# FFN1 as three float32r products, squares in two buffers and a new order of steps in a vision-transformer kernel

**Profiler page.** One profiled execution on the slowest core, in us unless ns is written; L12 is line 12 of the kernel. 1 busy time (PEld: TensorE's weight loads), 2 busy tenths in 40 slices (PEclk: granted clock), 3 DMA queues, 4 the chain that ended last, 5 costly groups with the idle time before them and its releaser, 6 DMA issues.

```text
span 2391.2 us, 53159 instructions
## 1 busy us (share of the span) xinstructions
PE 2179.2 (91%) x17024; PEld 1421.4 (59%) x17024; DVE 1952.8 (82%) x7229; ACT 1509.0 (63%) x4001; POOL 1237.0 (52%) x2372
## 2 busy tenths in 40 slices
PE   4789999999999999999999999999999999999886
PEld 2456666666666666666666666666666666666554
DVE  3577888888888888888888888888888888888863
ACT  2467666666766666776666676666667666667552
POOL 2345455555555555545555655555564555565431
PEclk7679999999999999999999999999999999999988
DMA  3211222111122211122211112221121222111100
GB/s 116 72 52 48 65 69 69 49 53 60 49 69 70 66 50 46 56 62 70 70 55 47 59 49 70 70 69 49 51 61 49 70 70 59 47 55 49 49 9 14
DMA packets 73475, 138.08 MB, mean 58 GB/s; under 512 B 14064, under 2 KB 64240, under 8 KB 68848
## 3 DMA queue, kind: packets, MB, share of 16 engines
q1 hardware_dynamic: 73200, 134.69, 18.5%
HBM read 43.07 MB, written 12.91 MB: 23 GB/s over the span
## 4 chain that ended last, share of the span: by engine, by line
PE 59%; DVE 29%; issue 7%; ACT 4%; POOL 1%; ACTq 0%; DVEq 0%; POOLq 0%
PE bankD L573 15%; PE bankD L467 8%; PE bankD L425 6%; DVE p L813 6%; DVE cn L846 4%; PE bankD L584 3%; DVE bankS L802 3%; DVE th L789 3%; PE bankD L475 3%; PE bankS L502 3%; PE bankT L525 3%; PE bankT L523 2%; PE bankD L457 2%; PE bankD L564 2%; DVE cn L851 2%
## 5 line engine op out<-in xcount | busy, mean ns | idle before, releaser
L813 DVE TENSOR_TENSOR p<-p 128x266 f16<-128x266 f32 x1024 | 553.6, 546 | 146.8 <-ACT p L701 141.1
L693 ACT ACTIVATE p<-bankT 128x266 f32<-128x266 f32 x1024 | 397.4, 388 | 402.8 <-PE bankT L525 313.5
L701 ACT ACTIVATE p<-p 128x266 f16<-128x266 f32 x1024 | 423.6, 420 | 52.2 <-PE bankO L546 39.5
L802 DVE CUSTOM_DVE_ANT_0 bankS<-bankS,rowmask 128x197 f32<-128x197 f32 x1024 | 408.0, 398 | 0.0
L573 PE MATMUL bankD<-l2T,wfc 128*128 128x394 f32 x1024 | 394.6, 509 | 0.6 <-issue 0.6
L584 PE MATMUL bankD<-hs,wproj 128*128 128x394 f32 x1024 | 393.7, 508 | 0.0
L940 POOL TENSOR_TENSOR hs<-rr 128x394 f32<-128x394 f32 x256 | 220.0, 864 | 268.4 <-ACT rr L713 268.4
L425 PE MATMUL bankD<-x_sb,wtok 128*128 128x392 f32 x768 | 292.8, 506 | 8.3 <-DMA btok<-b_tok 8.3
L798 DVE CUSTOM_DVE_ANT_0 bankS<-bankS,rowmask 69x69 f32<-69x69 f32 x1024 | 232.5, 227 | 71.9 <-PE bankS L502 68.5
L525 PE MATMUL bankT<-keymask,eyeb 128*128 128x197 bf16 x1024 | 258.6, 253 | 0.0
L523 PE MATMUL bankT<-qst,kst 99*128 99x197 bf16 x1024 | 257.3, 251 | 0.0
(11 more groups left out here) (109 smaller groups left out, 5725.4 us busy)
## 6 DMA issues: line engine op xcount, KB each, us to landing
qst<-part SPq DMA_DIRECT2D x192, 197.0 KB, 3.2
kst<-part SPq DMA_DIRECT2D x192, 197.0 KB, 3.0
x_sb<-x_t SPq DMA_DIRECT2D x32, 1176.0 KB, 5.4
out_t<-cn SPq DMA_DIRECT2D x32, 394.0 KB, 3.0
qst<-mp SPq DMA_DIRECT2D x192, 6.2 KB, 1.9
wfc<-w_fc SPq DMA_DIRECT2D x1, 1024.0 KB, 7.7
wproj<-w_proj SPq DMA_DIRECT2D x1, 1024.0 KB, 9.7
wtok<-w_tok SPq DMA_DIRECT2D x1, 768.0 KB, 4.1
```

What stands on the lines that cost most here:

```text
L693: act.activation(p32[:, n % 2, :], psum_of("st", n, p)[:, 0:PCOLS], ACT.Exp).then_inc(free_of("st", n, p), 1)
L701: act.activation(p1[:, n % 2, 0:PCOLS], p32[:, n % 2, :], ACT.Copy).then_inc(s_p1, 1)
L802: dve.tensor_tensor_reduce(out=tail, in0=tail, in1=rowmask[:, TAIL:PCOLS], scale=1.0, scalar=2 * NEG, op0=ALU.add, op1=ALU.max, accum_out= ...
L813: dve.tensor_tensor(p2[:, n % 2, 0:PCOLS], p32[:, n % 2, :], p1[:, n % 2, 0:PCOLS], ALU.subtract).then_inc(s_p2, 1)
```

**Old kernel.**

| | before |
|---|---|
| median of 3 runs | 2392.65 us |
| profiled execution, its own time | 2393.18 us |
| its span | 2391.2 us |
| TensorE matmul busy | 2179.2 us (91%) |
| VectorE busy | 1952.8 us (82%) |
| ScalarE busy | 1509.0 us (63%) |
| GpSimd busy | 1237.0 us (52%) |
| mean granted TensorE clock | 0.971 of full speed |

**Task.**

```python
q, k, v = (silu(x @ W.T) for W in (Wq, Wk, Wv))      # 16 heads of 16 features
scores = (q/(|q|+EPS)) @ (k/(|k|+EPS)).T * |q|*sq * |k|*sk     # causal mask, softmax, @ v, @ Wo.T
h = jnp.square(jax.nn.relu(jnp.einsum('bsd,fd->bsf', x, W_fc)))     # 256 -> 1024
y = jnp.einsum('bsf,df->bsd', h, W_proj)                            # 1024 -> 256
# five steps of mem = 0.9*mem + y - reset; output = spikes / 5
```

**Patch.**

- FFN1's weights and its input are held as an upper half (rounded to float32r) and a lower half (the remainder, float32r). A group of FFN1 is now six float32r matmuls (upper x upper, upper x lower, lower x upper, for two halves of the contraction) instead of two float32 ones.
- ScalarE writes the upper half of the input; a new VectorE step (`back2_rest`) subtracts it from PSUM for the lower half. GpSimd splits the weights once (`split_w`), from a copy that is loaded into `hs` in pieces of 256 columns.
- silu of q and k is written in place of tanh (`s2` is gone); the norm's small tiles move from `th` to the tile of `v2`, with waits for it.
- The squares of q and k have two buffers instead of four, and the norm matmul is four steps instead of one.
- Nearly every number of STEPS_AT is new.

```diff
-    "square": (-18.718, -18.047, -17.125, -16.153),
-    "norm_mm": (-15.836,),
+    "square": (-19.304, -17.747, -17.682, -15.719),
+    "norm_mm": (-18.077, -17.653, -17.612, -16.592),
+    "split_w": (9.596, 26.007),
...
-        "back2": ("D", [("back2_mm", m, "back2_out", m) for m in range(2)]),
+        "back2": ("D", [("back2_mm", m, "back2_rest", m) for m in range(2)]),
...
-        wfc = sb("wfc", [P, DC, FF])
+        wfcH = sb("wfcH", [P, DC, FF], F32R)
+        wfcL = sb("wfcL", [P, DC, FF], F32R)
...
-        s2 = sb("s2", [P, 4, T2])
-        sq = sb("sq", [P, 4, T2], F32R)
-        r2, nwr, rinv = (th[0:2 * HEADS, j, :] for j in range(3))
+        sq = sb("sq", [P, 2, T2], F32R)
...
-        v2 = sb("v2", [P, 4, D])
+        vflat = sb("vflat", [P, 3 * T2 + 2])
+        v2 = vflat[:, 0:4 * D].rearrange("p (t d) -> p t d", t=4)
+        r2, nwr, rinv = (vflat[0:2 * HEADS, j * T2:(j + 1) * T2] for j in range(3))
...
-            def norm(p, b, k):
-                pe.wait_ge(s_sq, 4 * (p + 1))
-                wait_free(pe, "norm", 0, p)
-                for c in range(4):
-                    mm = pe.matmul(psum_of("norm", 0, p)[:, 0:T2], hrows[:, c, :], sq[:, c, :], start=(c == 0), stop=(c == 3))
-                mm.then_inc(full_of("norm", 0, p), 1)
+            def norm(p, b, c):
+                pe.wait_ge(s_sq, 4 * p + c + 1)
+                if c == 0:
+                    wait_free(pe, "norm", 0, p)
+                mm = pe.matmul(psum_of("norm", 0, p)[:, 0:T2], hrows[:, c, :], sq[:, c % 2, :], start=(c == 0), stop=(c == 3))
...
                 for k in range(DC):
-                    mm = pe.matmul(psum_of("ffn1", f, p)[:, 0:T2], wfc[:, k, f * P:(f + 1) * P], l2T[:, k, :],
-                                   start=(k == 0), stop=(k == DC - 1))
+                    upper, lower = wfcH[:, k, f * P:(f + 1) * P], wfcL[:, k, f * P:(f + 1) * P]
+                    pe.matmul(y, upper, l2H[:, k, :], start=(k == 0), stop=False)
+                    pe.matmul(y, upper, l2L[:, k, :], start=False, stop=False)
+                    mm = pe.matmul(y, lower, l2H[:, k, :], start=False, stop=(k == DC - 1))
...
             def silu_v(p, b, t):
                 r = ROWS[t % 2]
+                if t == 0:
+                    dve.wait_ge(s_rn, 12 * (p + 1))
...
+            def back2_rest(p, b, m):
+                dve.wait_ge(s_l2, 2 * p + m + 1)
+                dve.tensor_tensor(l2L[:, m, :], psum_of("back2", m, p)[:, 0:T2], l2H[:, m, :],
+                                  ALU.subtract).then_inc(free_of("back2", m, p), 1)
```

More of the change, by code:

```diff
@@ L97 @@
 STEPS_AT = {
[L98 to L109, removed]
@@ L110 @@
-    "silu_qk": (-21.024, -19.292, -17.810, -17.159),
-    "square": (-18.718, -18.047, -17.125, -16.153),
-    "norm_mm": (-15.836,),
[L113 to L144, removed]
[3 rows of a table removed]
-    "exp": (21.255, 22.352, 23.568, 26.455, 28.397, 28.945, 31.680, 32.348, 33.124, 33.598, 33.993, 35.352,
[12 rows of a table removed]
[L161 to L176, removed]
@@ L177 @@
-    "spikes": (85.116, 85.308, 85.433, 85.570, 86.124, 86.220, 88.460, 89.900, 89.956, 90.004, 90.505, 90.981),
-    "store": (99.672,),
+    "load_x": (-52.499,),
+    "embed_mm": (-34.564, -34.345, -33.349, -31.895, -30.033, -29.451),
+    "embed_out": (-30.503, -28.737),
+    "turn1_mm": (-28.431, -28.252),
+    "turn1_out": (-27.049, -26.693),
+    "stats1": (-27.992, -27.800),
+    "rstd1": (-29.250,),
+    "apply1": (-23.002, -22.986, -22.750, -22.707),
+    "back1_mm": (-22.967, -22.806),
@@ new lines @@
+    "back1_out": (-21.477, -21.270),
+    "qk_mm": (-21.475, -20.781, -19.951, -17.984),
+    "tanh_qk": (-20.684, -19.793, -18.877, -17.434),
+    "silu_qk": (-20.864, -19.932, -18.961, -17.651),
+    "square": (-19.304, -17.747, -17.682, -15.719),
+    "norm_mm": (-18.077, -17.653, -17.612, -16.592),
+    "split_w": (9.596, 26.007),
+    "norm_out": (-15.446,),
+    "over_norm": (-15.400, -14.892, -14.285, -13.654, -13.485, -11.593, -11.504, -11.313, -10.396, -9.856,
+        -8.038),
+    "recip": (-9.443,),
@@ new lines @@
+    "gate": (-5.140,),
+    "g_mm": (-8.645, -7.985, -7.154, -5.071),
+    "q_hat": (-8.873, -8.637, -7.311, -6.723),
+    "part0_q": (-9.145, -5.355, -1.922, -0.347),
+    "rest_q": (-6.374, -3.041, -2.526, 0.139),
+    "part1_q": (-3.286, -1.260, -1.251, 1.204),
+    "part2_q": (-4.365, -3.443, -1.544, -0.366),
+    "restack": (-15.604, -14.575, -11.851, -9.216, -7.313, -5.692, -2.412, -2.029, 0.993, 1.958, 7.414, 9.067),
+    "v_mm": (-9.371, -7.250, -3.338, -0.528),
+    "tanh_v": (-9.219, -7.115, -0.653, 1.715),
@@ new lines @@
+    "silu_v": (-8.735, -6.712, -0.149, 7.059),
+    "part0_v": (-5.514, -3.805, -0.238, 7.619),
+    "rest_v": (-4.716, -4.640, 8.517, 10.526),
+    "part1_v": (0.329, 15.461, 20.252, 21.589),
+    "part2_v": (13.812, 23.542, 24.573, 26.296),
+    "score": (3.771, 5.672, 6.036, 6.562, 7.073, 7.847, 8.530, 9.021, 9.061, 10.406, 10.433, 11.121, 13.213,
+        14.184, 14.563, 15.789, 16.874, 17.726, 17.790, 18.811, 20.649, 21.393, 22.020, 23.147, 25.173,
+        29.658, 29.787, 31.315, 31.511, 33.235, 33.802, 34.125),
@@ new lines @@
+    "smax": (5.282, 6.045, 6.959, 7.764, 8.147, 8.205, 9.251, 9.810, 10.086, 10.232, 12.317, 12.821, 13.743,
+        15.545, 16.128, 16.421, 17.803, 18.600, 18.780, 19.439, 21.730, 22.747, 22.760, 24.791, 28.464,
+        30.672, 31.114, 32.283, 32.307, 32.614, 32.807, 33.309),
+    "max_mm": (16.555, 34.903),
+    "max1": (17.944, 35.721),
+    "max_rest": (17.661, 33.972),
+    "max2": (19.577, 37.185),
+    "max3": (20.403, 32.181),
+    "max_rows": (13.723, 43.733),
[3 rows of a table added]
+    "exp": (20.968, 21.892, 23.229, 25.382, 27.924, 28.537, 31.683, 32.208, 33.348, 33.599, 34.004, 35.239,
[12 rows of a table added]
@@ new lines @@
+    "o_div": (29.716, 33.906, 39.154, 44.483, 44.732, 53.633, 57.250, 59.209),
+    "ot_mm": (52.567, 56.900),
+    "ot_out": (52.123, 56.673),
+    "wo_mm": (59.905, 60.878),
+    "residual": (59.913, 60.424),
+    "turn2_mm": (61.474, 61.634),
+    "turn2_out": (62.307, 62.518),
+    "stats2": (61.728, 62.129),
+    "rstd2": (62.765,),
+    "apply2": (66.044, 66.104, 66.277, 67.186),
+    "back2_mm": (67.309, 67.413),
+    "back2_out": (67.911, 68.183),
+    "back2_rest": (67.585, 67.692),
+    "ffn1_mm": (68.202, 68.724, 69.945, 70.833, 72.311, 72.791, 76.617, 78.534),
@@ L179 @@
+    "relu": (69.777, 69.808, 73.130, 73.945, 75.829, 77.030, 77.181, 80.374),
+    "square_relu": (68.295, 69.695, 71.076, 71.901, 73.196, 73.958, 76.046, 78.763),
+    "ffn2_mm": (80.445, 81.661, 82.447, 83.075, 84.919, 85.713, 86.402, 88.211),
+    "spikes": (84.481, 84.628, 85.178, 85.232, 85.400, 86.506, 87.805, 88.692, 89.192, 89.293, 89.957, 91.606),
+    "store": (107.476,),
 }
@@ L299, in program @@
         st2, mv2, nw2 = sb("st2", [P, 4, 6]), sb("mv2", [P, 4, 2]), sb("nw2", [P, 3, 4])
-        l2T = sb("l2T", [P, DC, T2])
+        l2H = sb("l2H", [P, DC, T2], F32R)
+        l2L = sb("l2L", [P, DC, T2], F32R)
         rr = sb("rr", [P, 2, T2])
@@ L306, in program @@
         hcolsf = hs[0:2 * HEADS, 4:8, 0:P]
-        keymaskf = hs[:, 0, P:2 * P]
+        keymaskf = cn[:, 0, 0:P]
+        wfcf = hs[:, :, P:P + 256]
         bank = {f: [psum(f"bank{f}{n}") for n in range(BANKS[f])] for f in BANKS}
@@ L327, in program @@
         s_rd, s_ot = sem("denominators_inverted"), sem("heads_divided")
-        s_hs = sem("ffn_hidden")
+        s_hs, s_l2 = sem("ffn_hidden"), sem("l2_upper_half")
+        s_wsplit, s_nm = sem("w_fc_split"), sem("norm_quarters")
         s_cn, s_ow, s_out = sem("count_steps"), sem("out_ready"), sem("out_stored")
@@ L337, in program @@
         weights = [(wqk[:, :, :], w_qk), (wv[:, :, :], w_v), (rowmask[:, :], row_mask), (wo[:, :, :], w_o),
-                   (wfc[:, :, :], w_fc), (wproj[:, :, :], w_proj)]
+                   (wfcf, w_fc.rearrange("p k (a c) -> p (k a) c", c=256)), (wproj[:, :, :], w_proj)]
         block = ctx.enter_context(nc.Block())
@@ L477, in v @@
                 mm.then_inc(full_of("v", t, p), 1)
-            def norm(p, b, k):
-                pe.wait_ge(s_sq, 4 * (p + 1))
-                wait_free(pe, "norm", 0, p)
-                for c in range(4):
-                    mm = pe.matmul(psum_of("norm", 0, p)[:, 0:T2], hrows[:, c, :], sq[:, c, :], start=(c == 0), stop=(c == 3))
-                mm.then_inc(full_of("norm", 0, p), 1)
+            def norm(p, b, c):
[3 more added lines that the diff above has]
+                mm = pe.matmul(psum_of("norm", 0, p)[:, 0:T2], hrows[:, c, :], sq[:, c % 2, :], start=(c == 0), stop=(c == 3))
+                if c < 3:
+                    mm.then_inc(s_nm, 1)
+                else:
+                    mm.then_inc(full_of("norm", 0, p), 1)
             def g(p, b, c):
@@ L571, in ffn1 @@
                 wait_free(pe, "ffn1", f, p)
+                if p == 0:
+                    pe.wait_ge(s_wsplit, 2)
```

(43 more changed lines are left out.)

**Effect.** The edit saved 2.3% of the run time.

The changed kernel takes 2337.36 us (median of 4 runs, 2336.57 to 2338.45) against 2392.39 us of the kernel before: a ratio of 0.977, 95% interval 0.9754 to 0.9787, or 55 us less.

What follows compares the result with a forecast made beforehand. The prediction took TensorE to bound the kernel where the change acts (busy 91% of the span, 59% of the chain). 2392.65 us less 27 for TensorE plus 10 for VectorE gave about 2375 us, range 2350 to 2399 us.

Steps and rivals of the forecast that it cites:

- a place where part of the subtractions might hide: VectorE waits 141 us for ScalarE before the second part of p; an order made for the new steps can put subtractions there.
- the breaks: Norm matmul cut into four steps: 96 breaks added in TensorE's stream, estimated at a few us.
- the squares lie several slots apart: The squares' buffers and the norm's tiles bring waits, but should cost little since these steps lie several slots apart.
- The size of FFN1's saving: FFN1 on TensorE: six float32r matmuls take 1.22 us against 1.35 us, 0.13 us less a group, about 34 us over 256.
- The discount by shares of the chain: Gains count by an engine's chain share: TensorE 59% or somewhat more, 18 to 27 us gained; VectorE 29%, about 10 lost.
- VectorE's subtractions: 64 subtractions of 128 x 394 on VectorE at 0.556 us: 36 us of work, about 10 us lost.
- The rival of a loss: Subtraction and longer-held PSUM banks stall TensorE; VectorE's 36 us come nearly whole against 18 gained: 2410 us; chance of slower 0.15.

**Why the prediction was wrong.**

The prediction said 2375 us, from 2350 to 2399; measured were 2337 us. The direction was right, the size was off by a factor of three (18 us forecast, 55 us measured).

**The step that failed: the order was given no worth of its own, and the buffers and norm steps next to no cost.** The prediction took the new order only as a place where part of the subtractions might hide, and its sum has no term for the order or the buffers, and a few us for the norm steps. Four kernels on the new buffers, with either order and either arithmetic of FFN1, show the terms. With all else equal, the new order takes 56 us off the kernel with float32 FFN1 (2427.1 to 2371.3 us) and 67 us off the one with float32r (2404.0 to 2337.4 us). This is the main cause of the measured outcome: with the old order put back into the changed kernel, the four norm steps at places between the squares, it took 2404.0 us, 11 us more than the kernel before (ratio 1.0047, 1.0032 to 1.0062). Counted from the kernel before, 2393 us, the parts are +34 (buffers, silu in place and the norm matmul in four steps, under the old order), -23 (FFN1), -67 (order). Read the other way, with FFN1 put back to float32 under the new order and buffers the kernel took 2371.3 us: order and buffers together bring 22 us, net of the 34, and FFN1 brings another 34 us on top of them. Against the forecast, about 22 us of the 38 us missed are order and buffers, and about 17 us are FFN1 (34 us for a forecast of 17).

The direction came out right for a reason that the sum did not hold. Under the old order, whose profile the sum was made from, the change is a loss of 11 us.

**What the order does.** With float32 FFN1 on the new buffers, it shortens TensorE's waits for the attention's loop over heads: for ScalarE's exponential, VectorE's second part of p and VectorE's maxima together from 115 to 65 us in 2000 us (94 us in the kernel before). TensorE's idle time fell by 1.6 us a pair and its busy time by 0.6 us. The order also parts VectorE's steps from GpSimd's: the same 7229 instructions of VectorE took 1951.6 us under the old order and 1875.1 us under the new. As the cause of the order's gain this was tested in part, and it holds for a small part: when one step of the kernel before was moved out of the way of GpSimd, VectorE's busy time fell by 43 of these 77 us, and the kernel by 6 us (2392.2 to 2386.3 us). Which of the several hundred places bring the rest was not taken apart and stays open. So does how much the new order would bring with four buffers and one norm step, which was not run.

**The buffers and the four norm steps were called small; they were not.** The prediction named a few us for the breaks and trusted that the squares lie several slots apart. A slot is 2.2 us (a period of 70.5 us in 32), and with two buffers the third and the fourth square must follow the norm matmul that frees their buffer; under the old order they stand 0.5 and 0.8 slots behind it in the table. There these parts cost 34 us (2393.1 to 2427.1 us): 15 us for the four steps alone (2392.2 to 2407.2 us), 19 us for the rest, where ScalarE waits 32.9 us for a free buffer of squares; how much of the 19 us is this wait was not measured. Under the new order that wait is gone.

**The size of FFN1's saving was off.** The step was: four float32r matmuls of the norm take 0.81 us, so six take 1.22 us. But the 0.81 us are 0.18 us a matmul and an entry of 0.08 us that a group pays once. Six measured 1.17 us in the median over 256 groups, against 1.35 us before. The saving is 0.18 us a group, 46 us in all, instead of 34.

**The discount by shares of the chain.** FFN1 was forecast at 17 us net: 27 of TensorE, the upper end of its own 18 to 27 us, less 10 of VectorE. It measured 34 us under the new order and 23 under the old. VectorE's subtractions were over-priced: with them left out of the changed kernel it took 2332.0 us, about 5 us less for 34 us of work, though a wait for a DMA grew by 19 us in that run and may hide some more. TensorE's time passed on better than its 59% of the chain: 34 us measured net and 5 for the subtractions are 39 of 46 us under the new order. Under the old order even the net 23 us are half of the 46.

**The rival of a loss** said that the subtraction and the longer hold of the banks stall TensorE and end at 2410 us. The stalls are there, at a smaller size: in the changed kernel TensorE waits 19.5 us for the subtraction in 2000 us. Under the old order VectorE's busy time rose by 29 us with the subtractions (1951.6 to 1980.9 us), TensorE idled 5.05 instead of 4.74 us a pair, which is 10 us in 32 pairs, and FFN1 still won 23 us.

**What to carry to other kernels.**

In a pipeline of many interleaved steps, price a new order as a change of its own, and look for its gain in the idle time of the engine that binds; here it was worth 56 to 67 us on the new buffers, and the arithmetic 23 to 34 us. Before a change is credited to its arithmetic, run it with the old order and run the old arithmetic with the new order: either one alone tells half. Run the new order on the old buffers too, which is missing here: it tells what the order gains and what it only repairs. When a group of matmuls is priced from a shorter one, take the distance between two matmuls inside it and add the entry once.

**What the runs showed of the hardware.**

- A float32r matmul of 128 x 128 weights and 394 columns repeats every 0.18 us at a granted clock of 1.00, and after a bf16 matmul it takes 0.26 to 0.27 us. The Trainium skill, page "TensorE: Matmul & The Clock Gate", section "Back-to-back issue gap", gives N/2.4 + 2.5 ns for a single matmul's gap at the full clock, from which 167 ns for 394 columns is an estimate. The traces show about 180 ns for float32r matmuls in a row, and the measurement decides.
- Float32 takes 1.35 us for two such matmuls (four records), and the six float32r matmuls that replace them take 1.17 us: three float32r products in place of each save 13% of TensorE's time for FFN1.
- A VectorE step with inputs from SBUF took up to 2.83 us in the kernel before (median 617 ns) where GpSimd was busy with its own, and 621 ns at most where it met no step of GpSimd. The residual's add, with one input from PSUM, was beside a step of GpSimd that reads SBUF in 58 of its 64 times in the kernel after, and never took more than 570 ns; in the kernel before, never beside one, 569 ns.
